# Token scales through memory, weight pieces on another queue, and the last two tiles on VectorE

## The diff under test

- The token scales of a unit go from VectorE's five columns to a scratch in memory (`store_sx`) and come back spread over all partitions (`load_sx`), both on SyncE's queue; the transposes, their place in the ring and ScalarE's copies go. The first unit's scales are made seven slots earlier.
- The loads of the weight pieces are issued from GpSimd instead of SyncE, and in the first sequence in another pattern of slots.
- For the last two of the 64 output tiles the residual is loaded ahead, and VectorE scales, adds and takes the statistics; the others stay as they were.
- In the head, ScalarE makes its last three casts of Wk after the first copies of the product instead of between them; in a slot it now evicts two units ahead of the normalisation instead of one.

```diff
...
     if s == 0:
-        return [("A", i)]
+        return [("A", i - 2)] if 1 < i < 14 else [("A", 2 * i - 16), ("A", 2 * i - 15)] if i > 1 else []
     sums = [("A", 16 + i)] if s == 1 else []
...
-    yield "sx", 0
     for n in range(STEPS):
...
             yield "bc", j - 1
-        if k == 13 and j + 1 < NSEQ * NSB:
-            yield "sx", j + 1
         if 0 <= n - LAG < NPAIR:
...
-    order = [u for u in steps_b() if u[0] in ("F1", "sx", "Tm", "bc")]
+    order = [u for u in steps_b() if u[0] in ("F1", "Tm", "bc")]
     return {u: (r % 2, order[r - 2] if r >= 2 else None) for r, u in enumerate(order)}
...
-            def load_piece(n):
-                if n >= 2:
-                    kind, m = PIECES[n - 2]
-                    if kind == "A":
-                        w.wait_ge(S["aAbs"], m + 1)
-                    else:
-                        store_piece(m)
-                if n < len(PIECES):
-                    m = PIECES[n][1]
-                    e.dma_start(stage[n % 2][:, :], (d_w2t if m >= NP else d_w1t)[m % NP]
-                                ).then_inc(slot("pl", n)[0], 16)
             def store_xq(t):
...
                 e.dma_start(w1r[P % 8][:, :], d_w1q[P % NP]).then_inc(slot("w1", P)[0], 16)
+            def store_sx(u):
+                n = min(5, NTT - 4 * u)
+                w.wait_ge(S["vSx"], u + 1)
+                if u:
+                    w.wait_ge(*slot("sxl", u - 1))
+                e.dma_start(d_sx[4 * u:4 * u + n].rearrange("q p -> p q"), sxm[:, 0:n],
+                            allow_slow_non_contiguous=True
+                            ).then_inc(DS["sxs"][0], 16)
+            def load_sx(u):
+                m = 511 if u == LASTU else 512
+                w.wait_ge(DS["sxs"][0], 16 * u + 16)
+                if u >= 2:
+                    w.wait_ge(S["vE"], NP * (u - 1))
+                e.dma_start(sxb[u % 2][:, 0:m],
+                            d_sx.rearrange("q p -> (q p)")[512 * u + 1:512 * u + 1 + m]
+                            .unsqueeze(0).to_broadcast([128, m])).then_inc(slot("sxl", u)[0], 16)
...
-            next_piece = 0
             for t in range(NTT):
...
                             ).then_inc(slot("xr", t)[0], 16)
-                if t == 0:
-                    w.wait_ge(*slot("xt", 1))
-                    load_piece(0)
-                for _u in slot_pieces(t):
-                    next_piece += 1
-                    load_piece(next_piece)
                 transpose_p(t)
+                if t:
+                    for kind, m in slot_pieces(t - 1):
+                        if kind == "Q":
+                            store_piece(m)
                 if t >= 2:
                     store_xq(t - 2)
+                if t == NTT - 6:
+                    store_sx(0)
+                if t == NTT - 4:
+                    w.wait_ge(DS["sxs"][0], 16)
+                    e.dma_start(sx0, d_sx[0:1, 0:1].to_broadcast([128, 1])
+                                ).then_inc(DS["sx0"][0], 16)
                 if t == 3 * NT + 2:
...
                         load_w1(n)
-            load_piece(len(PIECES) + 1)
+            store_piece(2 * NP - 1)
+            load_sx(0)
             store_xq(NTT - 2)
...
                     store_xq(NTT - 1)
+                if n % NP == 4 and n // NP < LASTU:
+                    store_sx(n // NP + 1)
+                if n % NP == 13 and n // NP < LASTU:
+                    load_sx(n // NP + 1)
                 if n % NP == 2 and 2 <= n // NP + 1 <= LASTU:
...
+            def y_residual(yt):
+                w.wait_ge(*slot("yo", yt - 4))
+                e.dma_start(ob[yt % 4][:, :], d_x2[128 * yt:128 * yt + 128, :]
+                            ).then_inc(slot("ob", yt)[0], 16)
             def y_add(yt):
...
+            def load_piece(n):
+                if n >= 2:
+                    kind, m = PIECES[n - 2]
+                    if kind == "A":
+                        w.wait_ge(S["aAbs"], m + 1)
+                    else:
+                        w.wait_ge(S["vTern"], 3 * m + 3)
+                if n < len(PIECES):
+                    m = PIECES[n][1]
+                    e.dma_start(stage[n % 2][:, :], (d_w2t if m >= NP else d_w1t)[m % NP]
+                                ).then_inc(slot("pl", n)[0], 16)
+            load_piece(0)
+            next_piece = 0
             for t in range(NTT + 1):
+                if t < NTT:
+                    for _u in slot_pieces(t)[0:1]:
+                        next_piece += 1
+                        load_piece(next_piece)
                 if t >= 1:
...
                     load_xt(s + 1, i // 4)
+                if t < NTT:
+                    for _u in slot_pieces(t)[1:2]:
+                        next_piece += 1
+                        load_piece(next_piece)
             fill(0)
...
                         for yt in (m // 4 - 2, m // 4 - 1):
-                            stage_of(yt)
-            for yt in (4 * LASTU + 2, 4 * LASTU + 3):
-                y_mean(yt)
-            for yt in (4 * LASTU + 2, 4 * LASTU + 3):
-                y_normal(yt)
+                            if yt < LAST2:
+                                stage_of(yt)
+                if n == STEPS - 4:
+                    for yt in (LAST2, LAST2 + 1):
+                        y_residual(yt)
+            for k in range(2):
+                w.wait_ge(S["vY"], 4 * k + 4)
+                normal("gN", 3 * (NTT + k), k)
...
                     values(NTT - 1)
-                if what in ("F1", "sx", "Tm", "bc"):
+                if what in ("F1", "Tm", "bc"):
                     half, before = RB[(what, k)]
...
                         w.wait_ge(S["aS"], NTT)
-                if what == "sx":
-                    w.wait_ge(S["vSx"], k + 1)
-                    for q in range(4 if k == LASTU else 5):
-                        mm = e.transpose(bank(2 * half, 2)[:, q * 128:(q + 1) * 128],
-                                         sxm[:, q:q + 1].to_broadcast([128, 128]),
-                                         identF[:, :])
-                    mm.then_inc(S["pSx"], 1)
-                elif what == "F1":
+                if what == "F1":
                     u = k // NP
...
             def unit_scales(u):
-                w.wait_ge(S["pSx"], u)
+                if u:
+                    w.wait_ge(DS["sxs"][0], 16 * u)
                 w.wait_ge(S["vMean"], 8)
...
                 w.wait_ge(S["pF1"], P + 1)
-                w.wait_ge(S["aSx"], u + 1)
+                w.wait_ge(*slot("sxl", u))
                 w.wait_ge(S["aTap"], 2 * (P - 1))
...
                     mean_sum(t // NT - 1)
-                if t == NTT - 1:
+                if t == NTT - 8:
                     unit_scales(0)
...
                     token_quant(NTT - 1)
-                if k == 10 and j < LASTU:
+                if k == 2 and j < LASTU:
                     unit_scales(j + 1)
...
                     maxima(n - 2)
+            w.wait_ge(S["gN"], 3 * NTT)
+            for k in range(2):
+                yt = LAST2 + k
+                o = ob[yt % 4]
+                if k == 0:
+                    w.wait_ge(S["pY"], 2 * LASTU + 2)
+                else:
+                    w.wait_ge(S["pF2"], 2 * 16 * (LASTU + 1))
+                w.wait_ge(*slot("ob", yt))
+                w.wait_ge(S["vF"], 6 * LASTU + 6)
+                e.scalar_tensor_tensor(
+                    o[:, :], bank(4 + 2 * k, 2), scale2[LASTU % 2][:, 2 + k:3 + k], o[:, :],
+                    OP.mult, OP.add).then_inc(S["vY"], 1)
+                w.wait_ge(S["vY"], 4 * k + 1)
+                e.bn_stats(st12[k][:, 0:6], o[:, 0:512]).then_inc(S["vY"], 1)
+                e.bn_stats(st12[k][:, 6:12], o[:, 512:1024]).then_inc(S["vY"], 1)
+                link("vY", 4 * k + 3, e.bn_aggr(mv[k], st12[k][:, :]))
...
                     e.copy(head_place(u), bank(n % 8)).then_inc(S["aHead"], 1)
-                if n in (0, 2, 4):
-                    key_cast(5 + n // 2)
+                if n == 6:
+                    for k in range(5, 8):
+                        key_cast(k)
             for t in range(NTT + 1):
...
                 units = before + behind
-                early = 1
-                for u in units[0:early]:
+                for u in units[0:2]:
                     ring_out(u)
...
                     x_norm(t - 2)
-                for u in units[early:early + 1]:
-                    ring_out(u)
                 if t < NTT:
...
                     x_store(t - 2)
-                for u in units[early + 1:]:
+                for u in units[2:]:
                     ring_out(u)
...
-            def token_scales(u):
-                half, _before = RB[("sx", u)]
-                w.wait_ge(S["pSx"], u + 1)
-                w.wait_ge(S["vE"], 16 * (u - 1))
-                if u == 0:
-                    w.wait_ge(S["vTern"], 96)
-                    e.copy(sx0, bank(2 * half)[:, 0:1]).then_inc(S["aSx0"], 1)
```

(31 more changed lines are left out.)

## What the kernel has to compute

```python
x = layernorm(x + attention(x))          # Q = x Wq, K = x Wk, V = x Wv; causal softmax, one head of 1024
x = layernorm(x + ffn(x))                # x is 32 x 2048 x 1024, f32
def ffn(x):
    h = bit_linear(x, w1)                # 1024 -> 4096
    h = silu(depthwise_conv1d(h) + b)    # 3 taps along the tokens
    return bit_linear(h, w2)             # 4096 -> 1024
def bit_linear(x, w):
    s = 127 / max(|x|) per token;  xq = clip(round(x * s), -128, 127) / s
    m = 1 / mean(|w|);             wq = clip(round(w * m), -1, 1) / m
    return xq @ wq.T
```

## The kernel as it stood

| | us |
|---|---|
| time, median of 3 runs (lowest to highest) | 2990.58 (2850.72 to 3213.45) |
| the profiled execution's own time | 2852.13 |
| its span, slowest of 8 cores (fastest) | 2850.5 (2842.5) |
| busy in it: TensorE / VectorE / ScalarE / GpSimd | 2762.7 / 2282.0 / 1592.6 / 539.6 |

### One profiled run, no edit

The page is one execution under the profiler, slowest core; times in us unless marked ns, Lnnn a source line. Parts: engine busy times, 40 slices in busy tenths (PEclk is TensorE's granted clock), DMA queues, the critical chain, the costliest instruction groups (busy, mean ns, idle before and its releaser), DMA issues.

```text
span 2850.5 us, 44925 instructions; the slowest of 8 cores (2842.5 to 2850.5 us)
## 1 busy us (share of the span) xinstructions
PE 2762.7 (97%) x13201; PEld 1273.1 (45%) x13201; DVE 2282.0 (80%) x2909; ACT 1592.6 (56%) x2239; POOL 539.6 (19%) x1050
## 2 busy tenths in 40 slices
PE   7999999999999988999999999999999999999997
PEld 3444444444444433444444444444444444444443
DVE  1554666587687699898998998988989989989880
ACT  2543543332332275666766666666667766667653
POOL 0100100100000011222222322222223223222221
PEclk9999999999999999999999999999999999999998
DMA  9976888786596523546655656566466555565546
GB/s 225 258 198 175 232 242 250 182 237 192 155 256 196 148 59 111 152 141 163 166 159 158 162 151 173 142 173 173 143 159 171 156 159 161 153 174 141 149 137 184
DMA packets 329343, 492.87 MB, mean 173 GB/s; under 512 B 158720, under 2 KB 175360, under 8 KB 320784
## 3 DMA queue, kind: packets, MB, share of 16 engines
q1 hardware_dynamic: 284672, 370.46, 45.1%
q0 software_dynamic: 26000, 52.43, 11.4%
q10 hardware_dynamic: 18432, 67.12, 6.0%
HBM read 381.88 MB, written 92.28 MB: 166 GB/s over the span
## 4 chain that ended last, share of the span: by engine, by line
PE 80%; DVE 8%; issue 5%; ACT 2%; DMA 2%; POOL 1%; SPq 1%; DVEq 0%; ACTq 0%; POOLq 0%
PE ps L720 27%; PE ps L699 25%; PE ps L646 7%; PE ps L628 7%; PE ps L571 6%; PE ps L562 6%; DVE H L914 2%; DVE hs L861 2%; DVE HQ L894 2%; DVE x2b L818 1%; PE ps L577 1%; DMA wst<-wk 0%; ACT H L1160 0%; DMA wst<-wq 0%; DMA stage<-w1t 0%
## 5 line engine op out<-in xcount | busy, mean ns | idle before, releaser
L699 PE MATMUL ps<-XQ,w1r 128*128 128x512 bf16 x4096 | 933.2, 381 | 8.2 <-DVE hs L861 8.0
L720 PE MATMUL ps<-w2r,HQ 128*128 128x512 fp8e4 x4096 | 925.1, 380 | 4.1 <-ACT ob L1021 3.6
L914 DVE SCALAR_TENSOR_TENSOR H<-hs,convw,H 128x512 f32<-128x512 f32 (+1 forms) x1024 | 699.0, 744 | 2.2 <-ACT H L1135 1.3
L699 PEld LDWEIGHTS ps<-XQ,w1r 128*128 128x128 fp8e4 x4096 | 401.1, 98 | 491.7 <-issue 22.0
L720 PEld LDWEIGHTS ps<-w2r,HQ 128*128 128x128 bf16 x4096 | 400.9, 98 | 484.8 <-issue 11.6
L1160 ACT ACTIVATE H<-H,convb 128x512 f32<-128x512 f32 x512 | 340.4, 712 | 338.3 <-DVE H L914 338.1
L861 DVE TENSOR_TENSOR hs<-ps,sxb 128x1024 f32<-128x1024 f32 x256 | 312.0, 1219 | 106.7 <-PE ps L699 103.5
L1135 ACT ACTIVATE H<-hs,convw 128x512 f32<-128x512 f32 x512 | 338.6, 708 | 43.3 <-DVE HQ L897 16.7
L486 POOL COPY hs<-carry 128x4 f32<-128x4 f32 x192 | 172.5, 898 | 960.9 <-DVE H L914 960.9
L997 ACT CAST V<-ps 128x512 bf16<-128x512 f32 x128 | 74.6, 583 | 454.8 <-PE ps L562 454.3
L927 DVE TENSOR_TENSOR macc<-macc,abuf 128x1024 f32<-128x1024 f32 x240 | 292.1, 1217 | 5.1 <-ACT abuf L1170 5.0
(11 more groups left out here) (90 smaller groups left out, 1967.0 us busy)
## 6 DMA issues: line engine op xcount, KB each, us to landing
w2r<-w2q_s SPq DMA_DIRECT2D x512, 256.0 KB, 3.0
w1r<-w1q_s SPq DMA_DIRECT2D x256, 256.0 KB, 2.9
xres<-x SPq DMA_DIRECT2D x64, 512.0 KB, 5.1
stage<-w1t SPq DMA_DIRECT2D x32, 1024.0 KB, 8.3
x_s<-x2b ACTq DMA_DIRECT2D x64, 512.0 KB, 5.3
stage<-w2t SPq DMA_DIRECT2D x32, 1024.0 KB, 7.6
ob<-x_s POOLq DMA_DIRECT2D x64, 512.0 KB, 7.7
y<-ob ACTq DMA_DIRECT2D x64, 512.0 KB, 3.8
```

The costliest lines, as they stand in the source:

```text
L699: mm = e.matmul(bank(2 * half + c), w1r[k % 8][:, cd * 256 + c * 128:cd * 256 + (c + 1) * 128], XQ[u % 2][:, cd * 512:(cd + 1) * 512], sta ...
L720: mm = e.matmul(bank(4 + 2 * q + h), HQ[:, c * 512 + tok:c * 512 + tok + 128], wc[:, h * 512:(h + 1) * 512], start=(c == 0), stop=(c == NH ...
L914: e.scalar_tensor_tensor(o[:, 0:m], hv[:, c * 514 + k:c * 514 + k + m], convw[:, 3 * ch + k:3 * ch + k + 1], o[:, 0:m], OP.mult, OP.add).t ...
```

## A guess before measuring

TensorE was taken to bound the kernel almost everywhere, VectorE only the first unit after attention. The sum was 2851 - 17.5 - 5 - 8 - 1 = 2819.5, stated as 2820 us, between 2802 and 2846.

## On the chip

The edit cost 1.2% of the run time.

The changed kernel is slower: its time is 1.0124 times the time before, 95% interval 1.0072 to 1.0175, some 35 us of 2851, or about 2886 us. (The medians over all executions, 2890.1 against 2921.19 us, say little, because they also hold executions in which half of the chip ran at a lower clock; all ratios here leave those out.) The profiled execution took 2898.33 us, with spans of the cores from 2859.2 to 2896.6 us where they had lain between 2842.5 and 2850.5.

What follows compares the result with a forecast made beforehand.

Steps and rivals of the forecast that it cites:

- the largest chance: Whole kernel: a time within 2% of the time before, chance 0.86.
- The pieces' place: Loads on GpSimd's queue, in stretches where TensorE hardly waits: a gain of 1 us together with the order of copies.
- the order of copies: ScalarE's copies, in stretches where TensorE hardly waits: a gain of 1 us together with the pieces on GpSimd's queue.
- The other side: Some 60 slots: pieces queue behind input loads, ScalarE waits, TensorE idles 1.5 us a slot; 2910 us, slower by over 2%: 0.06.
- The transposes: Long stretch bounded by TensorE: about 64 transposes of 273 ns leave the time whole, 17.5 us.
- The 5 us around the first scales: Ahead of and in the first unit: scales sent early remove TensorE's and VectorE's idle time, some 5 us.
- The end: After TensorE stops: with the residual loaded beforehand, about 10 of 17.8 us remain, so 8 us go.

## Afterwards

### Why the prediction was wrong

The time, about 2886 us, lies above the stated 2802 to 2846 us, though within 2% of the time before, as the largest chance had it.

**The pieces' place was priced, with the order of copies, at a gain of 1 us, and it cost as much as the whole loss.** The prediction said that moving the loads touches stretches where TensorE hardly waits. Putting the pieces alone back on SyncE brought the changed kernel from 1.0124 to 0.9989 of the time before, 38 us; moving them alone, with nothing else changed, cost the kernel before some 36 us. In the eight slots with two pieces GpSimd issued them behind its work on the normalisation, which waits for VectorE's statistics, which come after VectorE's work on the piece: a ring. In two of the slots it also issued them right behind a load of 1 MB of input. VectorE idled 55.5 us for its pieces in the eight slots on one core, where it had idled 4.8. The eight slots together went from 137.9 to 161.5 us: 17.0 of the 23.6 us more fell on the two slots behind an input load and 6.6 on the other six. With the two loads moved ahead of both the normalisation and the input loads, on the same queue, they took 139.1; no run moved them ahead of one alone. The step that failed was to judge a move between in-order queues by how busy the stretch had been, and not by what stands ahead of the moved instruction in its new queue, and on whom that waits.

**The other side was named, at 6%, and its mechanism is in the trace, in two slots instead of some 60.** The prediction let the pieces queue behind the large input loads and stop ScalarE in each of some 60 slots, for 2910 us. In the two slots behind an input load this is what one core shows: ScalarE waits 13.0 us for its piece, and TensorE 4.7 us for ScalarE's eviction. What the prediction did not have is the ring, which delays the loads in all eight slots, and VectorE, which waits longest. The time was nearer to that case than to the likeliest one.

**The transposes were mis-sized threefold.** 64 times 0.273 us was to give 17.5 us. The long stretch, from the fourth unit to the last pair, with 12 groups of transposes, came out 5.2 us shorter through memory than with the transposes, 0.43 us for a group of five, net of what the way through memory costs there. 273 ns is what one takes from start to end; they overlap, and the next matmul starts 0.54 us after the first of five. The trace of before says so in its groups of lines, which give these 64 transposes 9.1 us of busy time in all beside the mean of 273 ns:

```profile
L676 PE MATMUL ps<-identF,small 128*128 128x128 f32 x64 | 9.1, 273 | 0.0
```

The Trainium skill, in "Perfetto Trace Analysis" under "Identifying the Most-Contended Engine", says that matmul busy share is no good measure of how close a kernel is to roofline, because pipelined instructions look smaller in the trace. These rows agree that pipelining misleads, but here the duration of one instruction looks larger than what it costs.

**The 5 us around the first scales came, and the first unit brought some 3 us more.** The prediction gave 5 us to sending the first scales early, mainly VectorE's wait of 5.68 us for the product with the values, and said that the unit's other transposes bring little. The unit takes 91.6 us with the transposes put back and 83.0 without them. The wait of 5.7 us lies in this unit, on every core with the transposes and on none without. The rest goes with VectorE's waits for F1, 3.2 to 5.2 us a core before and none after. That the transposes took a place in a ring of two which F1 needs would explain these; it was argued, not tried. Ahead of the unit nothing was gained: from tile 56 to the first pair the kernel takes 127.8 us with the pieces put back, 127.7 with the transposes put back too, 127.4 before.

**The store of the scales was not priced at all.** 2.5 KB in pieces of 4 bytes take 10.3 us to land. In the third unit the store held up ScalarE's first output stores for some 10 us and made units 1 and 2, the second and the third, 9 to 11 us longer than before. Moved by three pairs, it freed them and lengthened the long stretch by 14 us, so what it costs depends on where in the unit it is issued.

**The end was right**: 7.8 us gained for 8 forecast. The order of copies, priced with the pieces at 1 us, gave 4.6 us in the head, which the tiles behind took back and more: with only these copies and the last tiles changed, the head, up to attention's first tile, is 5.1 us shorter, tiles 0 to 15 are 4.9 us longer and tiles 16 to 55 another 4.1. Of the gains, 30.5 us in the prediction's sum without the 1 us, little was left even without the pieces' move: the mean core of the profiled execution is 9 us faster than before, and the timed kernel 3 us.

**Open**: why pieces on GpSimd's queue still cost 1.0075 against 0.9989 once their order is mended. Single cores then wait up to 15.8 us for a transposed tile, and only in kernels with both, pieces on GpSimd and scales through memory, did the last eight slots of attention lose 8 to 16 us on a core; the pieces alone were seen there on four cores only. In the three cases where SyncE was held there at a store for 12.7 to 13.0 us, it is the first store of ternary weights behind the first store of the token scales, which had been issued 15 to 18 us earlier. This points to the scales' store here too, but no run moved that store, and what in the transfers does it was not isolated.

### What to carry to other kernels

Before a load moves to another engine's queue, write down what stands ahead of it there, instructions and large transfers, and whom that waits for; if the chain leads back to the consumer of the load, the loop's length can become the slot's time, however idle the engine is. Cut such a loss slot by slot before naming one cause: a mean over eight slots hid that two of them held most of it. Price a small TensorE operation by the busy time of its group or by the distance to the next start, not by the duration of one. A transfer's cost is not its bytes: look at what is issued in the microseconds behind it.

### What the runs showed of the hardware

A store of 640 single words to memory (2.5 KB) landed after 10.3 us in the median, while loads of 256 KB on the same queue took 3.9 to 4.2. In the changed kernel's third unit it kept another engine's DMA issue, of 0.34 us elsewhere, for 9.5 to 14.5 us on the eight cores; with the store issued three pairs later the same issue took 2.3 to 3.8 us. In the changed kernel only the first output store was held so: at the fifth, again 1.2 to 5.0 us behind a store of the scales, the issue took 0.34 to 0.37 us. With the pieces back on SyncE two cores show a later one of 5.4 to 5.6 us. Why only the first was not tried. The Trainium skill, in "DMA: Bandwidth & Descriptors" under "Why small descriptors are slow (HBM only)", gives a fixed cost for each packet and each descriptor. A slow landing of so many small pieces goes with that, though no run shows that these costs make up the 10.3 us; the held issue on another engine's queue is beyond it.

The Trainium skill, in "DMA: Bandwidth & Descriptors" under "Issuing engines are not separate DMA queues", says that transfers started by different engines run on the same 16 DMA engines and interleave, and that issuing from several saves only issue time. Here little was gained by the second queue: in the 24 slots after the eight, the stretch is 331.6 us with the pieces on GpSimd and 331.5 with them on SyncE, all else changed, and 325.2 against 327.7 in the kernel before.
